# GpSimd's elementwise work given to VectorE and ScalarE, y's biases added by a matmul, and the opening reordered

**Profiler page.** The page is one execution under the profiler, slowest core; times in us unless marked ns, Lnnn a source line. Parts: engine busy times, 40 slices in busy tenths (PEclk is TensorE's granted clock), DMA queues, the critical chain, the costliest instruction groups (busy, mean ns, idle before and its releaser), DMA issues.

```text
span 148.0 us, 2203 instructions
## 1 busy us (share of the span) xinstructions
PE 134.8 (91%) x780; PEld 116.9 (79%) x780; DVE 105.5 (71%) x152; ACT 51.3 (35%) x85; POOL 39.3 (27%) x34
## 2 busy tenths in 40 slices
PE   7886926999997999999998799999999999999992
PEld 7775705887875888988977689889899898999891
DVE  2399996577998769988879976675786557933331
ACT  4573004332444465731796032630308112001100
POOL 1277799200991340570606000000000000000000
PEclk9997895599999999999999999999999999999999
DMA  4999940148978499391003003940003000030012
GB/s 139 328 353 402 406 188 4 13 130 227 304 151 213 133 308 341 90 203 21 0 0 141 1 4 142 141 142 0 0 30 112 0 0 0 4 142 0 0 45 101
DMA packets 23960, 18.36 MB, mean 124 GB/s; under 512 B 17264, under 2 KB 17936, under 8 KB 23440
## 3 DMA queue, kind: packets, MB, share of 16 engines
q1 hardware_dynamic: 23808, 17.21, 38.8%
q0 software_dynamic: 144, 1.05, 1.8%
HBM read 14.06 MB, written 4.19 MB: 123 GB/s over the span
## 4 chain that ended last, share of the span: by engine, by line
PE 69%; DVE 19%; issue 3%; DMA 3%; ACT 2%; SPq 1%; DVEq 0%; ACTq 0%
PE bank L770 15%; PE bank L771 14%; PE bank L772 14%; PE bank L915 5%; PE bank L920 5%; PE bank L916 5%; PE bank L789 4%; DVE y_gelu L563 4%; DMA w_raw<-in_attn_w2t 3%; DVE cond_lo_sb L587 2%; PE bank L890 1%; DVE mask_sb L667 1%; PE bank L895 1%; DVE zsum L680 1%; PE bank L894 1%
## 5 line engine op out<-in xcount | busy, mean ns | idle before, releaser
L915 PE MATMUL bank<-w_hi,down_hi 128*128 128x256 f32 x64 | 16.4, 289 | 0.0
L916 PE MATMUL bank<-w_hi,down_lo 128*128 128x256 f32 x64 | 16.0, 282 | 0.0
L770 PE MATMUL bank<-s_hi,cond_hi_sb 128*128 128x512 f32 x32 | 13.2, 413 | 1.4 <-DVE cond_lo_sb L587 1.3
L770 PE MATMUL bank<-up_hi,w_hi 128*128 128x512 f32 (+1 forms) x36 | 13.3, 368 | 1.3 <-DVE w_lo L712 1.3
L770 PE MATMUL bank<-ffn_hi,w_hi 128*128 128x512 f32 (+1 forms) x36 | 13.6, 377 | 0.0
L771 PE MATMUL bank<-ffn_lo,w_hi 128*128 128x512 f32 (+1 forms) x36 | 13.2, 367 | 0.0
L772 PE MATMUL bank<-ffn_hi,w_lo 128*128 128x512 f32 (+1 forms) x36 | 13.2, 367 | 0.0
L771 PE MATMUL bank<-up_lo,w_hi 128*128 128x512 f32 (+1 forms) x36 | 13.2, 366 | 0.0
L772 PE MATMUL bank<-up_hi,w_lo 128*128 128x512 f32 (+1 forms) x36 | 13.2, 366 | 0.0
L772 PE MATMUL bank<-s_hi,cond_lo_sb 128*128 128x512 f32 x32 | 12.5, 391 | 0.0
L771 PE MATMUL bank<-s_lo,cond_hi_sb 128*128 128x512 f32 x32 | 12.5, 390 | 0.0
(11 more groups left out here) (133 smaller groups left out, 323.9 us busy)
## 6 DMA issues: line engine op xcount, KB each, us to landing
x_slot<-in_x SPq DMA_DIRECT2D x8, 256.0 KB, 3.0
x<-in_x SPq DMA_DIRECT2D x2, 1024.0 KB, 8.8
spilled<-x SPq DMA_DIRECT2D x8, 256.0 KB, 4.5
s<-spilled SPq DMA_DIRECT2D x8, 256.0 KB, 2.7
out<-x SPq DMA_DIRECT2D x7, 256.0 KB, 2.1
w_raw<-in_attn_w SPq DMA_DIRECT2D x4, 256.0 KB, 4.2
w_raw<-in_attn_w2t SPq DMA_DIRECT2D x4, 256.0 KB, 4.5
mask_sb<-in_mask SPq DMA_DIRECT2D x1, 1024.0 KB, 6.8
```

Of the source, the lines that this page charges most:

```text
L770: pe.matmul(dst, lhs_hi, rhs_hi, start=first, stop=False)
L915: pe.matmul(dst, down_hi[:, q, cols], z_hi_sb[:, q, :], start=q == 0, stop=False)
L916: pe.matmul(dst, down_lo[:, q, cols], z_hi_sb[:, q, :], start=False, stop=False)
```

**Starting point.**

| | before |
|---|---|
| median of 3 runs | 147.57 us (147.24 to 151.65) |
| the profiled execution: its time, its span | 149.84 us, 148.0 us |
| TensorE (PE) busy | 134.8 us (91%) |
| VectorE (DVE) busy | 105.5 us (71%) |
| ScalarE (ACT) busy | 51.3 us (35%) |
| GpSimd (POOL) busy | 39.3 us (27%) |
| chain that ended last | PE 69%, DVE 19%, issue 3%, DMA 3%, ACT 2% |

**Computes.**

```python
# step 1
agg_w = einsum('bk,koi->boi', att, weight[..., 0]);  agg_b = att @ bias_k   # att: softmax of a small MLP of cond_128
c     = einsum('boi,bih->boh', agg_w, x) + agg_b[:, :, None]
attn  = einsum('ds,td->st', w1, w2) * sparse_mask                           # 512 x 512
x     = x + gelu(einsum('bds,st->bdt', c, attn) + b2)
# step 2
z     = conv1d(x, weight, taps=9, groups=4) + ctx[:, :, None] + bias[None, :, None]
h     = einsum('bsi,eir->bser', z, lora_down)                               # coeffs: softmax of a router
x     = x + z @ W_org.T + einsum('be,bser,ero->bso', coeffs, h, lora_up)
```

**Patch.** GpSimd keeps only fills. VectorE takes its subtractions and makes `mix` for all tiles, two tiles at a time (`mix_pair`). ScalarE rounds all four chunks of w2, which VectorE did. The loads of w1 go out from ScalarE's queue, the others in a new order; x is loaded tile by tile into the place of the residual. The bias of c and b2 are no longer added on VectorE: the bias of c times the column sums of s, and b2, are added to y in PSUM by one more matmul for each tile (`y_bias`, over 128 rows of parts: `bias_lhs` and `bias_rhs`); the column sums are eight matmuls against ones. So ScalarE and VectorE split cond straight from PSUM, and Gelu reads PSUM. The loops over y's tiles are unrolled.

```diff
@@ -269,32 +260,46 @@
...
+            sp.dma_start(small_sb[:, :], small).then_inc(small_in, 16)
+            sp.dma_start(w2_raw[:, 0, :], attn_w2t[0]).then_inc(w2_in[0], 16)
+            sp.dma_start(w2_raw[:, 1, :], attn_w2t[1]).then_inc(w2_in[1], 16)
+            sp.dma_start(const_sb[:, :], const).then_inc(const_in, 16)
+            sp.dma_start(w2_raw[:, 2, :], attn_w2t[2]).then_inc(w2_in[2], 16)
+            sp.dma_start(w2_raw[:, 3, :], attn_w2t[3]).then_inc(w2_in[3], 16)
+            sp.dma_start(kernels_sb[:, :, :], kernels_k).then_inc(kernels_in, 16)
+            sp.dma_start(bias_k_sb[:, :, :], bias_k).then_inc(bias_k_in, 16)
+            load_mask(0)
+            load_x(0)
+            load_mask(1)
+            load_x(1)
+            sp.dma_start(b2_sb[TAIL:P, :, :], attn_b2).then_inc(b2_in, 16)
+            load_x(2)
+            load_x(3)
+
+            for s in (w1_hi_ok, w1_lo_ok):
                 sp.wait_ge(s, Q)
             sp.dma_start(down_raw[:, :, :], lora_down).then_inc(down_in, 16)
...
@@ -320,58 +325,9 @@
         def _(pool):
             nc.gpsimd.memset(ones[:, :], 1.0).then_inc(ones_ok, 1)
             nc.gpsimd.memset(ones_r[:, :].bitcast(F32), 1.0).then_inc(ones_r_ok, 1)
-            for d in range(Q):
-                pool.wait_ge(w2_hi_ok, d + 1)
-                nc.gpsimd.tensor_tensor(w2_lo[:, d, :], w2_raw[:, d, :], w2_hi[:, d, :].bitcast(F32), ALU.subtract).then_inc(w2_lo_ok, 1)
-
-            def lo_parts(raw, hi, lo, hi_ok, done):
-                for d in range(Q):
-                    pool.wait_ge(hi_ok, d + 1)
...
-                pool.wait_ge(mix_sums, n)
-                sums = mix_prod[:, NH:NT, :, 0:left] if left > 1 else mix_rows[:, NH:NT, :].unsqueeze(3)
-                nc.gpsimd.tensor_tensor(sums, mix_prod[:, NH:NT, :, 0:left], mix_prod[:, NH:NT, :, left:2 * left],
...
-            pool.wait_ge(mix_sums, n)
-            nc.gpsimd.tensor_tensor(mix[:, NH:NT], mix_rows[:, NH:NT, :].unsqueeze(3).broadcast_to([P, NT - NH, C, BT]),
-                                    cpart("own_block").unsqueeze(1).unsqueeze(1).broadcast_to([P, NT - NH, C, BT]),
-                                    ALU.mult).then_inc(mix_then_x1, 1)
...
-            nc.gpsimd.tensor_tensor(conv_lo[:, 0, :], conv_raw[:, 0, :], conv_hi[:, 0, :].bitcast(F32), ALU.subtract).then_inc(conv_w_ok, 1)
-            nc.gpsimd.tensor_tensor(conv_lo[0:2 * ER, 1, :], conv_raw[0:2 * ER, 1, :], conv_hi[0:2 * ER, 1, :].bitcast(F32),
-                                    ALU.subtract).then_inc(conv_w_ok, 1)
 
             pool.wait_ge(s_mm, Q)
             nc.gpsimd.memset(edge.bitcast(F32), 0.0).then_inc(zeros_ok, 1)
-            lo_parts(down_raw, down_hi, down_lo, down_hi_ok, down_ok)
-
-            pool.wait_ge(down_ok, Q)
-            pool.dma_start(up_raw[:, :, :], lora_up).then_inc(up_in, 16)
-            lo_parts(ffn_raw, ffn_hi, ffn_lo, ffn_hi_ok, ffn_ok)
-            lo_parts(up_raw, up_hi, up_lo, up_hi_ok, up_ok)
...
+            def w2_part(d):
+                act.wait_ge(w2_in[d], 16)
+                nc.scalar.copy(w2_hi[:, d, :], w2_raw[:, d, :]).then_inc(w2_hi_act, 1)
+
+            for d in range(Q):
+                act.dma_start(w1_raw[:, d, :], attn_w1[d]).then_inc(w1_in[d], 16)
+            act.wait_ge(ones_ok, 1)
+            load_table(ACT.Gelu, 0)
             w1_part(0)
+            w2_part(0)
             act.wait_ge(small_in, 16)
             act.wait_ge(mlp_mm, 1)
-            nc.scalar.activation(h1[:, :], h1_ps, ACT.Gelu, bias=part("b0")).then_inc(gelus, 1)
+            nc.scalar.activation(h1[:, :], h1_ps, ACT.Gelu, bias=part("b0")).then_inc(mlp_gelu, 1)
             act.wait_ge(mlp_mm, 2)
-            nc.scalar.activation(h2[:, :], h2_ps, ACT.Gelu, bias=part("b1")).then_inc(gelus, 1)
+            nc.scalar.activation(h2[:, :], h2_ps, ACT.Gelu, bias=part("b1")).then_inc(mlp_gelu, 1)
             w1_part(1)
+            w2_part(1)
             load_table(ACT.Exp, 1)
-            w1_part(2)
             act.wait_ge(soft, 3)
             nc.scalar.activation(att_exp[:, :], logits[:, :], ACT.Exp, accum_out=att_sum[:, :]).then_inc(att_exp_ok, 1)
+            w1_part(2)
+            w2_part(2)
             w1_part(3)
+            w2_part(3)
             load_table(ACT.Gelu, 2)
+
...
+            def hi_of_cond(t):
+
+                act.wait_ge(cond_mm, t + 1)
+                if t >= 2:
                     act.wait_ge(y_mm, t - 1)
-                nc.scalar.copy(cond_hi_sb[:, u], cond32[:, u]).then_inc(cond_hi, 1)
...
+                nc.scalar.copy(cond_hi_sb[:, t % 2], cond_ps[t % 2][:, :].rearrange("p (q n) -> p q n", q=Q)).then_inc(cond_hi, 1)
...
+            def gelu(t):
+
+                act.wait_ge(y_mm, t + 1)
+                if t >= 2:
+                    act.wait_ge(x1_ok, t - 1)
+                nc.scalar.activation(gelu_sb[:, t % 2, :], y_ps[t % 2][:, :], ACT.Gelu).then_inc(gelu_ok, 1)
...
-                for k, u in ((q * 2 + 1, 1), (q * 2 + 2, 0)):
-                    hi_of_cond(k + 1, 1 - u, True)
-                    act.wait_ge(down_in, 16)
-                    nc.scalar.copy(down_hi[:, bass.ds(k - 1, 1), :], down_raw[:, bass.ds(k - 1, 1), :]).then_inc(down_hi_ok, 1)
-                    gelu(k, u, k)
+                nc.scalar.copy(conv_hi[:, v, :], conv_raw[:, v, :]).then_inc(conv_hi_ok, 1)
+            act.wait_ge(cs_mm, 1)
+            nc.scalar.copy(bias_rhs[0:B, :], cs_ps[0:B, :]).then_inc(cs_hi_ok, 1)
+            nc.scalar.copy(bias_rhs[2 * B:3 * B, :], cs_ps[2 * B:3 * B, :]).then_inc(cs_hi_ok, 1)
+            hi_of_cond(2)
+            hi_parts(down_raw, down_hi, down_in, down_hi_ok, (0,))
+            gelu(0)
+            gelu(1)
+            hi_of_cond(3)
+            hi_parts(down_raw, down_hi, down_in, down_hi_ok, (1,))
+            gelu(2)
+            hi_of_cond(4)
+            hi_parts(down_raw, down_hi, down_in, down_hi_ok, (2,))
...
-            def w_parts(d):
-                dve.wait_ge(w2_in[d], 16)
-                nc.vector.tensor_copy(w2_hi[:, d, :], w2_raw[:, d, :]).then_inc(w2_hi_ok, 1)
+            def w_lo_parts(d):
                 dve.wait_ge(w1_hi_ok, d + 1)
                 nc.vector.tensor_tensor(w1_lo[:, d, :], w1_raw[:, d, :], w1_hi[:, d, :].bitcast(F32),
                                         ALU.subtract).then_inc(w1_lo_ok, 1)
-
+                wait_w2_hi(dve, d)
+                nc.vector.tensor_tensor(w2_lo[:, d, :], w2_raw[:, d, :], w2_hi[:, d, :].bitcast(F32),
+                                        ALU.subtract).then_inc(w2_lo_ok, 1)
 
...
+            def mix_pair(j):
+
+                tiles = slice(2 * j, 2 * j + 2)
+                if j:
+                    dve.wait_ge(mix_step, 2 * j)
+                nc.vector.tensor_tensor(mix_prod[:, :], att_rows[:, tiles, :].unsqueeze(2).broadcast_to([P, 2, C, KC]),
+                                        kernels_sb[:, :, :].unsqueeze(1).broadcast_to([P, 2, C, KC]),
+                                        ALU.mult).then_inc(mix_step, 1)
+                dve.wait_ge(mix_step, 2 * j + 1)
+                nc.vector.tensor_reduce(mix_rows[:, tiles, :], mix_prod[:, :], AX.X, ALU.add).then_inc(mix_step, 1)
+                dve.wait_ge(mix_step, 2 * j + 2)
+                nc.vector.tensor_tensor(mix[:, tiles], mix_rows[:, tiles, :].unsqueeze(3).broadcast_to([P, 2, C, BT]),
+                                        cpart("own_block").unsqueeze(1).unsqueeze(1).broadcast_to([P, 2, C, BT]),
+                                        ALU.mult).then_inc(mix_ok, 1)
+
+            dve.wait_ge(att_mm, 1)
+            nc.vector.tensor_copy(att_rows[:, :, :], att_rows_ps.rearrange("p (t k) -> p t k", t=NT)).then_inc(att_rows_ok, 1)
+            dve.wait_ge(att_rows_ok, 1)
+            dve.wait_ge(kernels_in, 16)
+            mix_pair(0)
+
+            def lo_of_cond(t):
+
+                dve.wait_ge(cond_hi, t + 1)
+                if t >= 2:
+                    dve.wait_ge(y_mm, t - 1)
+                nc.vector.tensor_tensor(cond_lo_sb[:, t % 2], cond_ps[t % 2][:, :].rearrange("p (q n) -> p q n", q=Q),
+                                        cond_hi_sb[:, t % 2].bitcast(F32), ALU.subtract).then_inc(cond_lo, 1)
...
+            mask_chunk(0)
+            mask_chunk(1)
+            lo_of_s(0)
+            lo_of_cond(0)
+            mask_chunk(2)
+            lo_of_s(1)
+            lo_of_cond(1)
+            mask_chunk(3)
+            lo_of_s(2)
+            lo_of_s(3)
             dve.wait_ge(ctx_mm, 1)
             nc.vector.tensor_tensor(ctx_sb[:, :, :], ctx_ps.rearrange("p (g b) -> p g b", g=GROUPS),
                                     part("ctx_bias").unsqueeze(2).broadcast_to([P, GROUPS, B]), ALU.add).then_inc(ctx_ok, 1)
+            mix_pair(1)
...
+            for v in range(2):
+                nc.vector.tensor_copy(agg_parts[v * B:(v + 1) * B, :], agg[:, :]).then_inc(agg_ok, 1)
+            dve.wait_ge(agg_ok, 2)
```

(183 more changed lines are left out.)

277 lines of the change are left out of this document (81 added, 196 removed).

**After the run.** The kernel now needs 4.1% less time.

| | before | after |
|---|---|---|
| median | 149.42 us (5 runs, 147.24 to 151.65) | 142.18 us (5 runs, 141.82 to 145.28) |
| ratio to before | | 0.959, 95% interval 0.947 to 0.972 |
| the profiled execution: time, span | 149.84 us, 148.0 us | 144.94 us, 143.4 us |
| VectorE (DVE) busy | 105.5 us | 98.3 us |
| GpSimd (POOL) busy | 39.3 us | 1.5 us |

The kernel became faster by 4%, and 142.18 us lies inside the forecast range. The granted clock reads 1.00 in that stretch, so what made them slow is not shown.

A forecast was written before the change was run, and what follows sets the result against it. Up to 62 us, waits in front of TensorE bound the kernel; behind that TensorE works almost without a break. About 12 us gained, about 2 and 0.9 paid: 9 us, 2 kept back, so 140.3 us, range 136.5 to 145.0.

The forecast's parts named there:

- Y's start, forecast 12 us earlier: Opening: with GpSimd emptied, s products start near 13 us and y's first matmul at 20.5 us, about 12 us earlier.
- The change empties GpSimd of this work: Opening: VectorE's 5.64 us mix product and GpSimd's elementwise products exclude each other; alone such an operation takes 0.69 us.
- The y stage, forecast about 3 us longer: Up to the fourth y tile the new order gives up about 2 us; four other tiles pay 0.9 us.
- the fifteen matmuls named in that sum: Y stage: eight column-sum matmuls (1.9 us), three bias matmuls, and one for each of four other y tiles (0.23 us each).
- VectorE's chain for the bias rows: Before the fourth y tile: VectorE makes the bias rows, estimated 7 us, partly hidden.
- the 2 us that it kept back: Taken off the summed 9 us gain, for matmuls at the slow clock and for VectorE arriving late.
- The strongest way to slower: Opening: 5.64 us belongs to the product itself; four such pairs on VectorE's path, about 155 us; slower by over 2%: 0.05.

**Why the prediction was right in the time, and wrong in its parts.**

Two marks split the time: y's start is the first matmul of y, and the y stage runs from there to the transposes behind the first convolution. The trace called undisturbed is that of the kernel after with three more warming matmuls in the opening (8 and 4 in place of 7 and 2). Its median is 142.29 us against 142.18, and it is free of the slow first matmuls that the profiled execution after the change has.

**The main cause.** The change takes VectorE out of two kinds of trouble in the kernel before. First, GpSimd's products ran ahead of VectorE's product for mix, which took 5.64 us in place of 0.69 while TensorE stood for 4.13; when GpSimd was only made to wait until that mix was done, with no work moved, the kernel before went from 148.43 to 144.62 us. Second, VectorE added a bias to cond and to y of every tile; without these sixteen additions it went from 148.43 to 144.57. With both edits it took 140.68 against 148.33: within the noise the two add up, to 7.7 us. The new way to add the biases then costs about 4 us again (the kernel after without it has a span 4.1 us shorter, with the same slow first matmuls in both traces; the medians are 1.3 us apart). The opening gives a part of that back: y starts at 21.8 us in the undisturbed kernel after and at 27.7 in the kernel before with both edits.

The Trainium skill (SBUF — State Buffer, section Who interferes with whom) says that a VectorE instruction with two SBUF inputs contends with a GpSimd instruction that reads SBUF, that one of the two blocks fully, and that with at most one SBUF input, outside VectorE's two-port modes, there is no contention. By that rule, the traces agree: 5.64 against 0.69 us for the same product with and without GpSimd, and up to 3.00 us for the low part of cond from SBUF against 0.68 with one input in PSUM, both beside GpSimd.

**Y's start, forecast 12 us earlier: nearly right.** In the undisturbed trace of the kernel after it comes at 21.75 us, 10.7 us earlier than at 32.41. The forecast gave all of this to the removal of GpSimd's work. The order alone, GpSimd behind VectorE's mix, gives 4.3 us of it. The collision cost more than its own length: behind TensorE's wait its granted clock was 0.53 from 25 to 30 us, near the lower of its two levels, and ten s matmuls took 0.43 us each in place of 0.23 and the first tile of cond 1.71 in place of 0.89, 2.8 us together; with GpSimd behind the mix the clock was 1.00 there. With that edit and no additions y still started only at 27.66 us: TensorE waited 2.66 us for GpSimd's bias terms, behind that wait its granted clock was 0.66 from 20 to 25 us, partly the lower level, where the undisturbed kernel after shows 1.00, and a subtraction of the mask stage took 4.72 us beside GpSimd. These parts were not taken away one by one.

**"The change empties GpSimd of this work" as the reason: only half of it.** With GpSimd's work put back into the kernel after (all but its bias terms), the span grew by 0.8 us beside a trace with the same slow first matmuls, and the median by 2.3, not by 4 or more. In the opening a multiplication for mix took 2.85 us in place of 0.42 and y started 2.3 us later; in the y stage VectorE, relieved of the mix of six tiles and of the weights' low parts, gave 1.4 us of it back (34.5 against 35.9 us). What hurt most was one GpSimd operation ahead of one VectorE operation that TensorE was waiting for.

**The y stage, forecast about 3 us longer: mis-sized.** It went from 30.1 to 35.9 us, 5.8 longer. The bias path in it measured 4.0 us, where 2.9 had been summed, less than the fifteen matmuls named in that sum, 3.5 us at 0.23. The matmuls are nearly all of it: without the biases TensorE is busy 29.2 us in the stage with 157 matmuls, with them 32.9 with 172. VectorE's chain for the bias rows, put at 7 us and partly hidden, took 4.8 us (29.05 to 33.80) and is nearly hidden: TensorE stands only 0.3 us longer with it. The rest is in part VectorE's new load. Without any biases the y stage is 31.9 us in the kernel after and 28.3 in the kernel before, 3.6 longer, and TensorE stands 2.7 us in it instead of 0.1; 1.9 of these are waits for mix, which VectorE now makes for all tiles. For this the forecast had only the 2 us that it kept back, partly for VectorE arriving late. The remainder was not taken apart.

**A gain that the forecast lacked.** It treated the matmul for the biases as a cost only and never counted VectorE's sixteen additions as removed. In the kernel before they are worth 1.8 us in the y stage and 2.6 us behind the transposes (82.9 against 85.5 us), where the forecast saw nothing change. There the last two tiles' additions stood on VectorE in front of the first group's router: its first step starts 11.4 us behind the transposes' start before (73.92 and 62.55) and 7.8 without the additions (67.91 and 60.11), and the 1.3 us that TensorE waited for the low part of h is gone.

**The sum.** Undisturbed, the three stretches changed by -10.7, +5.8 and -2.3 us, 7.2 together, from 148.0 to 140.8 us of span. The forecast had -12, +3 and nothing, and kept 2 back, which is 7 as well. That it meets the measured time is in part luck: an opening 1.3 us and a y stage 2.9 us dearer than forecast are met by the 2 us kept back and by a later gain of 2.3 that was not seen.

**The strongest way to slower fell.** It was that the 5.64 us belong to the product itself. The same product takes 0.69 us in the kernel after, and in the kernel before as soon as GpSimd waits.

**The other parts of the change.** The new order of loads and ScalarE's rounding of w2 gave no gain clear of the noise: with both undone the kernel after took 141.56 us against 142.18, and y started at 20.9 us. The loads of x tile by tile and the unrolled loops were not tested alone.

**What to carry to other kernels.**

Where VectorE and GpSimd work side by side, look for a VectorE operation on SBUF that is several times longer than its twin and ends just behind a GpSimd operation. Before moving work, try to move only the order: one wait gave 3.8 us here, while taking GpSimd's work off it, in a kernel where VectorE's product already came first, was worth 0.8 to 2.3 us. When an addition leaves an engine, count both the operation and whether the next reader can now read PSUM. Price what replaces it on the engine that holds the stage: here fifteen matmuls on TensorE made nearly all of the 4 us, and a chain of several us on VectorE almost none.

**What the runs showed of the hardware that was not expected.**

- A waiting VectorE operation can be passed over when two GpSimd operations follow each other. In the kernel before, the product stood from 15.90 us; GpSimd's first operation ended at 17.6, its second ran from 17.56 to 20.99, and the product ended at 21.54 us. It is not always so: in the same trace a low part of cond stood from 38.38 us, GpSimd's operation ended at 39.55 and its next one began at 39.51, and VectorE's ended at 40.10. What decides it is not shown.
- Matmuls can take twice as long while the granted clock reads 1.00. In the profiled execution of the kernel after, TensorE's first s matmuls took 1.91 us for four from 9.49 us at that reading; with three more warming matmuls in the opening they took 1.09.
